# A deformable 3x3 convolution on eight cores: taps sampled from a transposed image strip by strip, and weighted afterwards

## The chip, the cores and the metric

The kernel runs on all 8 cores of one Trainium2 chip. A core has five engines that work side by side: TensorE (PE, its weight loads shown apart as PEld), VectorE (DVE), ScalarE (ACT), GpSimd (POOL) and SyncE (SP), and 16 DMA engines. The metric is the device time of one execution in microseconds, that of the slowest core. Two cores share an image: core 2b + h computes the output channels 64h to 64h + 63 of image b. Nothing is exchanged between cores; what both halves need, both compute.

## The reference

The input x is 4 images of 128 channels, 128x128 pixels, float32. First, a small attention over the channels of the last 32x32 patch (up to four layers, ended by an F-test) replaces that patch. Then:

```python
xd = relu(group_norm(conv1x1(x, w1), g1, b1))      # 128 -> 32 channels
offset1 = conv3x3(xd, w_off)                       # 18 channels: dy, dx per tap
out1 = deform_conv(xd, offset1, w_def)             # below
out = out1 + xd
out = relu(group_norm(conv1x1(out, w3), g3, b3)) + x
...
py = gy + ky + dy
px = gx + kx + dx
...
sampled = corner(y0, x0, wy0 * wx0) + corner(y0, x0 + 1, wy0 * wx1) + corner(y0 + 1, x0, wy1 * wx0) + corner(y0 + 1, x0 + 1, wy1 * wx1)
return jnp.einsum('bckhw,ock->bohw', sampled, w.reshape(w.shape[0], C, K * K))
```

A tap is thus a bilinear sample of xd at a position of its own, and the weight of a neighbour at distance d is max(0, 1 - |d|) in x times the same in y. The kernel takes the neighbours within one pixel of the undisturbed tap (offsets up to 1); a third phase, which both kernels skip by a branch unless an offset is larger than 1, covers the rest.

## The kernel before

**First phase** (`phase1`, L131): patches and attention, the 1x1 convolution to 32 channels with the statistics of its group norm, the first rows of xd. SyncE's queue loads x, GpSimd's own queue loads constants (`sel32`, `wz`, `woff`, `ident`).

**Second phase** (`phase2`): the image is cut into 8 strips (`CHUNKS`) of 16 rows (`ROWS`), a strip into 4 groups of 4 rows. TensorE's order is written out by `row_events` and `side_uses`; the other engines follow it through semaphores. The 128 pixels of an image row lie on 128 partitions.
- Offsets: `fill_side` "conv" (L1101) makes the 18 offsets of a strip and the xd that is added at the end; VectorE splits dx into three bf16 parts (`offsets`, L1200 and L1201), TensorE transposes them (L1106) into `pxrows`.
- Hats: for each tap of a group `positions` (L1118) multiplies `pxrows` by a 0/1 matrix, so that `ps_px` holds the distance of each source column (partition) to each of 512 sample positions; ScalarE takes the absolute value (L1030) into `dist`; VectorE (L1214) or GpSimd (L950) makes min(d, 1) - 1, the negative weight in x. `ON_DVE` and `ON_POOL` share out the taps.
- z: `fill_z` (L1078) multiplies each row of xd (split into two numbers, L984 and L934) by all nine tap weights; ScalarE copies it to `z` (L992, L993).
- Sampling: per row and tap one matmul (L1165) of the 128x128 hat by three rows of z, 96 columns. VectorE multiplies the 27 results of a row by the weights in y, `hy` (L1257, 480 and 384 columns), and sums them (`total`, L1222). GpSimd adds xd (`residual`, L943). TensorE turns the result (L1081) and forms its Gram matrix for the group norm (L1085); ScalarE keeps both (L1067, L999).
- Loads for later strips (`load_shifted`, L881; `xs`, L910) are issued by SyncE.

TensorE multiplies float32 in two passes over the columns, each a record of its own in the trace; bf16 takes one. Some matmuls in the first phase use a part of the array: `128*32` in the trace is a tile of 128 rows and 32 columns (L397, the 1x1 convolution, four column tiles), `32*32` a tile of 32 rows and columns (L462, the attention, row tile b with column tile b).

**Last phase** (`phase4`): the 1x1 convolution to 64 channels (L1524) with its group norm, whose statistics come from the Gram matrix (L1562 on), ReLU, the addition of x, and 16 stores of 256 KB.

## Time and profile before

| | us |
|---|---|
| three runs: median, lowest, highest | 707.34, 705.05, 709.49 |
| the profiled execution | 704.41 |
| its span, slowest of 8 cores (688.1 to 702.6) | 702.6 |
| busy PE, DVE | 589.2 (84%), 545.5 (78%) |
| busy ACT, POOL | 343.7 (49%), 265.2 (38%) |

The span is the time between the first and the last instruction on the slowest core; 1.8 us of the execution lie outside it. Busy shares are means over phases of different make. The granted clock of TensorE ("PEclk") is given as a share of 2.4 GHz.

### The profile page before, as it was taken

How to read it: one execution, taken by the hardware profiler on the slowest of the kernel's cores; microseconds unless marked ns; L12 is line 12 of the kernel's file. 1: busy time of each engine (PE TensorE's matmuls, PEld its weight loads, DVE VectorE, ACT ScalarE, POOL GpSimd, SP SyncE). 2: the span in 40 equal slices, each digit the busy share in tenths (PEclk: the TensorE clock that was granted, in tenths of full speed). 3: DMA queues.
4: the chain of work that ended last, by engine and by line, in shares of the span. 5: the costliest groups of instructions: out<-in, count | busy, mean ns of one | idle time of the engine just before them, and what ended most of it. 6: DMA issues, size and time to landing. Idle time of an engine off the chain costs nothing. (4 is left out here: it accounts for less than half of the span.)

```text
span 702.6 us, 13492 instructions; the slowest of 8 cores (688.1 to 702.6 us)
## 1 busy us (share of the span) xinstructions
PE 589.2 (84%) x5157; PEld 491.7 (70%) x5157; DVE 545.5 (78%) x920; ACT 343.7 (49%) x791; POOL 265.2 (38%) x190
## 2 busy tenths in 40 slices
PE   1778989647989799989989989989989999569555
PEld 0234434224779799988988989989989989569433
DVE  0344665467565969999999999999999999948924
ACT  0202312105654656766666658658567656324014
POOL 5100040001223654646556556646555544234000
PEclk9988768666766959989999989989989998858959
DMA  8969999700680600300419310121030000000037
GB/s 248 286 177 313 282 276 294 179 0 1 141 157 2 117 0 1 57 2 16 72 31 195 68 31 21 40 48 38 17 72 16 2 2 1 0 1 1 0 70 240
DMA packets 45300, 61.79 MB, mean 88 GB/s; under 512 B 5107, under 2 KB 34995, under 8 KB 44720
## 3 DMA queue, kind: packets, MB, share of 16 engines
q1 hardware_dynamic: 44576, 59.98, 34.0%
...
q0 software_dynamic: 224, 0.54, 0.2%
q10 hardware_dynamic: 432, 0.37, 0.2%
...
## 5 line engine op out<-in xcount | busy, mean ns | idle before, releaser
L1165 PEld LDWEIGHTS ps_u<-z,hats 128*128 128x128 f32 x2304 | 353.9, 211 | 15.4 <-issue 3.5
L1165 PE MATMUL ps_u<-z,hats 128*128 128x96 f32 x2304 | 349.3, 289 | 3.5 <-DVE prod L1257 3.5
L950 POOL TENSOR_SCALAR hats<-dist 128x512 f32<-128x512 f32 x93 | 184.6, 1985 | 135.4 <-ACT dist L1030 93.1
L1222 DVE TENSOR_REDUCE conv<-prod 128x32 f32<-128x864 f32 x128 | 210.0, 1641 | 0.0
L1030 ACT ACTIVATE dist<-ps_px 128x512 f32<-128x512 f32 x288 | 166.3, 595 | 61.8 <-PE ps_px L1118 56.2
L1257 DVE TENSOR_TENSOR prod<-ps_u,hy 128x480 f32<-128x480 f32 (+1 forms) x256 | 142.7, 598 | 10.7 <-PE ps_u L1165 9.6
L1118 PE MATMUL ps_px<-pxrows,sel 66*128 66x512 bf16 x288 | 120.7, 419 | 20.0 <-POOL hats L950 11.8
L1214 DVE TENSOR_SCALAR hats<-dist 128x512 f32<-128x512 f32 x195 | 91.4, 503 | 36.8 <-ACT dist L1030 36.3
L993 ACT ACTIVATE z<-ps_z 128x288 f32<-128x288 f32 x126 | 51.6, 410 | 39.1 <-PE ps_z L1078 38.5
L1118 PEld LDWEIGHTS ps_px<-pxrows,sel 66*128 66x128 bf16 x288 | 37.0, 129 | 29.6 <-issue 21.9
L1078 PE MATMUL ps_z<-wzq,xq 128*128 128x288 f32 x126 | 51.0, 405 | 1.9 <-ACT z L993 1.8
L397 PE MATMUL ps_y<-xr,w_in 128*32 128x480 f32 x256 | 44.0, 723 | 4.3 <-issue 2.5
L1101 PEld LDWEIGHTS ps_side<-woff,shifted 96*128 96x128 f32 x320 | 44.4, 204 | 0.0
L1101 PE MATMUL ps_side<-woff,shifted 96*128 96x150 f32 (+2 forms) x320 | 43.6, 295 | 0.0
L943 POOL TENSOR_TENSOR o<-conv,offs 128x128 f32<-128x128 f32 x32 | 19.6, 611 | 54.5 <-issue 36.3
L521 DVE BATCH_NORM_STATS2 y2stat<-ps_y 128x6 f32<-128x480 f32 x32 | 21.1, 658 | 23.3 <-PE ps_y L397 23.1
...
L416 PE MATMUL ps_k<-patch,proj 128*32 128x512 f32 x32 | 18.7, 717 | 15.6 <-DMA others<-in_patches 15.6
L999 ACT ACTIVATE gram<-ps_side 32x32 f32<-32x32 f32 x132 | 24.8, 188 | 13.8 <-PE ps_side L1085 12.0
L934 POOL TENSOR_TENSOR xq<-xs,xq 64x512 fp32r<-64x512 f32 x16 | 20.8, 1300 | 24.8 <-ACT xq L984 24.0
L329 ACT ACTIVATE xres<-ps_y 128x256 f32<-128x256 f32 x16 | 6.2, 384 | 48.6 <-PE ps_y L406 48.6
L934 POOL TENSOR_TENSOR xq<-xres,xq 64x512 fp32r<-64x512 f32 x12 | 15.5, 1288 | 37.6 <-ACT xq L984 37.3
...
## 6 DMA issues: line engine op xcount, KB each, us to landing
...
xs<-xd_padded SPq DMA_DIRECT2D x64, 64.0 KB, 2.1
...
```

What stands on the lines that cost most here:

```text
L397: mm = nc.tensor.matmul(ps_y2[IMG[b], h, 0:UNIT], wf, xr[:, j, b, h * UNIT:(h + 1) * UNIT], start=True, stop=True)
L934: in_turn(nc.gpsimd.tensor_tensor(xq[2 * IC:, t % 2, rows, :], piece_of(t, n)[2 * IC:], xq[2 * IC:, t % 2, rows, :], ALU.subtract), low_re ...
L950: in_turn(nc.gpsimd.tensor_scalar(hats[:, group % 2, k, :, :].rearrange("p r w -> p (r w)"), dist[:, (TAPS * group + k) % DISTS, :], 1.0, ...
L993: nc.scalar.activation(z[:, (t + 1) % 2, :, row, :], made, ACT.Copy).then_inc(z_drained, 1)
L1030: nc.scalar.activation(dist[:, q % DISTS, :], ps_px[:, q % 2, :], ACT.Abs).then_inc(px_drained, 1)
L1078: nc.tensor.matmul(z_bank(n)[:, 0:TAPS * IC], xq[:, (t + 1) % 2, row, :], wzq[:, :], start=True, stop=True).then_inc(z_filled, 1)
L1101: mm = nc.tensor.matmul(ps_side[:, OFFS * lo:OFFS * hi + OFFS], shifted[:, HALO - 1 + half * n + r, :], woff[:, lo - r + 2:hi - r + 3, :]. ...
L1118: nc.tensor.matmul(ps_px[:, q % 2, :], sel[:, k, :], pxrows[:, group // GROUPS % 2, GROUP * g:GROUP * g + GROUP, :].rearrange("p r w -> p ...
L1165: mm = nc.tensor.matmul(ps_u[:, i % 2, k // SPLITAT, n * K * IC:(n + 1) * K * IC], hats[:, g % 2, k, r, :], z[:, t % 2, k, i + ky:i + ky + ...
L1214: nc.vector.tensor_scalar(hats[:, group % 2, k, :, :].rearrange("p r w -> p (r w)"), dist[:, (TAPS * group + k) % DISTS, :], 1.0, -1.0, AL ...
L1222: nc.vector.tensor_reduce(conv[:, g % 2, r, :], prod[:, i % 2, :, :].rearrange("p m o -> p o m"), AX.X, ALU.add).then_inc(row_summed, 1)
L1257: done = nc.vector.tensor_tensor(prod[:, i % 2, lo:hi, :], ps_u[:, i % 2, bank, 0:(hi - lo) * IC].rearrange("p (m o) -> p m o", o=IC), ove ...
```

## The change

The second phase is rewritten, and the other phases are fitted to it.
- The pixels of a strip now lie along the free axis. Four windows of 32 columns, which overlap by 4, take the four quarters of the partitions: 16 rows x 28 output columns each, and the 16 columns at the right edge are shared out in groups of 4 rows, so that a tile has 512 columns. SyncE loads the windows of xd (`load_strips`, 8 DMAs a strip), VectorE transposes them in blocks of 32x32 into `xT` (`turn`, one instruction of 896 columns).
- The offsets (`fill` "conv", four column tiles) come out in that layout. GpSimd cuts them into three bf16 parts (`cut`, four steps), and 8 DMAs (`place_cuts`) put them on the partitions that the position matmuls read.
- Per tap two position matmuls (`offsets`: x and y), three passes of ScalarE (`distance`, `fall`), one clamp and three products of VectorE (`triangle`, `weigh`) into `planes`, and one negation on GpSimd (`positive`), all over 128x512.
- `sample` multiplies 32x32 blocks of `xT` by `planes`: each of the four row tiles writes the column tile of the same number (`TURN` is zero everywhere), one group of rows after the other, for three taps (a row of the 3x3) at a time and in two halves; what was sampled in 32 channels is copied by ScalarE (`keep`), and only then multiplied by the tap weights (`add_taps`, a 128x128 block diagonal) and summed in PSUM. VectorE adds xd (`add_up`).
- The 1x1 convolution to 64 channels (`fill` "h") and the statistics of its group norm (`count`) move into the loop; the last phase keeps the normalisation, the addition of x and the stores, now 32 of 128 KB.
- The first phase loads `wbd` and larger tables on GpSimd's queue instead of `wz` and `woff`, and no longer rounds its last rows for z.

```diff
+WINDOW = 32
+STRIDE = WINDOW - 4
+MAIN = ROWS * STRIDE
+EDGE = W - 4 * STRIDE
+EDGE_FROM = W - WINDOW + HALO
+EDGE_ROWS = GROUP + 4
+XW = (ZROWS + EDGE_ROWS) * WINDOW
+XW_SETS = 3
+PLANE_SETS = 3
+BLOCKS = [("main", 0, 6), ("main", 6, 11), ("main", 11, 16), ("rest", 0, 4)]
+PAIRS = ((0, 1), (2, 3))
+TURN = (0, 0, 0, 0)
+HCHUNK = ROWS * W // 2
+LAST_LOADS = 4
+CONV_STEP = lambda t: 0 if t else 1
+H_STEP = 2 * K + 2
+CUT_AT = {5: (0, 1), 6: (2, 3)}
+CUT_LATER = lambda t: 0 if t else 1
+REACH_AT = 5
+TURN_AT = 7
+ADD_AT = TAPS + 5
...
-                for dst, src in ((ident[:, :], a["ident"]), (sel32[:, :, :], a["sel"]), (wz[:, :], a["wz4"]), (woff[:, :, :], a["woff_rows"])):
...
+                for dst, src in ((sel32, a["sel"]), (fixed, a["fixed"]), (w36[:, :, :], a["w36"]), (wbd[:, :, :, :], a["wbd"])):
...
+                def load_strips(t):
+                    if t >= XW_SETS:
+                        sp.wait_ge(sums_ready, t - XW_SETS + 1)
+                    row = t * ROWS + PADROWS - HALO
+                    for q in range(4):
+                        line = slice(IC * q, IC * q + IC)
+                        for at, first_row, rows, col in ((0, row, ZROWS, STRIDE * q + 1 - HALO), (ZROWS * WINDOW, row + GROUP * q, EDGE_ROWS, EDGE_FROM + 1)):
+                            place = first_row * PW + col
+                            sp.dma_start(xw[line, t % XW_SETS, at:at + rows * WINDOW].rearrange("p (r j) -> p r j", j=WINDOW),
+                                         pattern(xdp[:, place:place + 1], (PW, rows), (1, WINDOW))).then_inc(xw_loaded[t % XW_SETS], 16)
+                def place_cuts(t):
+                    sp.wait_ge(cut_step, CUTS * (t + 1))
+                    if t >= 2:
+                        sp.wait_ge(y_filled, TAPS * (t - 1))
+                    for to, first in ((pxd, 0), (pyd, TAPS)):
+                        for q in range(4):
+                            line = WINDOW * q
+                            sp.dma_start(to[line:line + SPLIT * TAPS, t % 2, :],
+                                         cuts[line + first:line + first + TAPS, :, :].rearrange("p n w -> p (n w)")).then_inc(px_loaded, 16)
...
+                def positive(s):
...
+                    in_turn(nc.gpsimd.tensor_scalar(hatp[:, s % 2, :], hat[:, s % 2, :], -1.0, 1.0, ALU.mult, ALU.mult), hatp_ready, s + 1)
...
+                def cut(t, stage):
...
+                    if stage == 0:
+                        pool.wait_ge(side_drained, number("conv", 0, t))
+                        at_least(pool, px_loaded, 16 * PLACED * t)
+                        in_turn(nc.gpsimd.tensor_copy(cuts[:, 0, :], x36[:, :]), cut_step, number_)
+                    elif stage == 1:
+                        in_turn(nc.gpsimd.tensor_tensor(left[:, :], x36[:, :], cuts[:, 0, :], ALU.subtract), cut_step, number_)
+                    elif stage == 2:
+                        in_turn(nc.gpsimd.tensor_copy(cuts[:, 1, :], left[:, :]), cut_step, number_)
+                    else:
+                        in_turn(nc.gpsimd.tensor_tensor(cuts[:, 2, :], left[:, :], cuts[:, 1, :], ALU.subtract), cut_step, number_)
...
-                def hat(group, k):
...
-                    in_turn(nc.gpsimd.tensor_scalar(hats[:, group % 2, k, :, :].rearrange("p r w -> p (r w)"), dist[:, (TAPS * group + k) % DISTS, :],
-                                                    1.0, -1.0, ALU.min, ALU.add), *hats_made(group, k))
...
+                def distance(s):
+                    act.wait_ge(d_filled, s + 1)
+                    at_least(act, hat_ready, s - 1)
+                    nc.scalar.activation(away[:, s % 2, :], ps_d[:, :], ACT.Abs).then_inc(away_ready, 1)
+                def fall(s):
+                    act.wait_ge(y_filled, s + 1)
+                    at_least(act, planes_ready, s - 1)
+                    nc.scalar.activation(ydown[:, s % 2, :], ps_y[:, :], ACT.Copy)
+                    nc.scalar.activation(ady[:, s % 2, :], ps_y[:, :], ACT.Abs).then_inc(y_ready, 1)
+                def keep(n):
+                    act.wait_ge(v_filled, n + 1)
+                    at_least(act, taps_added, n - 1)
+                    for g in PAIRS[n % 2]:
+                        done = nc.scalar.activation(vs[:, V_AT[g]:V_AT[g + 1]], ps_v[:, g, 0:K * WIDTHS[g]], ACT.Copy)
...
+                        for ky in range(K):
+                            for q in range(4):
+                                mm = nc.tensor.matmul(bank[WINDOW * q:WINDOW * q + WINDOW, 0:MAIN], w36[:, ky, :],
+                                                      shifted[:, HALO - 1 + ky:HALO - 1 + ky + ROWS, STRIDE * q:STRIDE * q + STRIDE],
...
+                        pe.wait_ge(sums_ready, t + 1)
+                        for ph in range(2):
+                            b = 2 * ph + n
+                            target = bank[OWN * ph:OWN * ph + OWN, :].rearrange("p (r w) -> p r w", w=W)
+                            for q in range(4):
+                                nc.tensor.matmul(target[:, :, STRIDE * q:STRIDE * q + STRIDE], w3[:, q, :], sums[:, GROUP * b * STRIDE:GROUP * (b + 1) * STRIDE],
+                                                 start=(q == 0), stop=False, skip_group_check=True)
+                            mm = nc.tensor.matmul(target[:, :, W - EDGE:], w3[:, b, :], sums[:, MAIN:], start=False, stop=True, skip_group_check=True)
...
+                def offsets(s):
+                    t, k = divmod(s, TAPS)
+                    pe.wait_ge(px_loaded, 16 * PLACED * (t + 1))
+                    at_least(pe, away_ready, s)
+                    nc.tensor.matmul(ps_d[:, :], sel2[:, 0, k, :], pxd[:, t % 2, :], start=True, stop=True).then_inc(d_filled, 1)
+                    at_least(pe, y_ready, s)
+                    nc.tensor.matmul(ps_y[:, :], sel2[:, 1, k, :], pyd[:, t % 2, :], start=True, stop=True).then_inc(y_filled, 1)
+                def add_taps(n):
+                    u, pair = divmod(n, 2)
+                    t, ky = divmod(u, K)
+                    pe.wait_ge(v_kept, n + 1)
+                    if ky == 0 and pair == 0:
+                        at_least(pe, sums_ready, t)
+                    for g in PAIRS[pair]:
+                        for kx in range(K):
+                            mm = nc.tensor.matmul(ps_sum[:, SUM_AT[g]:SUM_AT[g + 1]], wbd[:, TURN[g], K * ky + kx, :],
+                                                  vs[:, V_AT[g] + kx * WIDTHS[g]:V_AT[g] + (kx + 1) * WIDTHS[g]],
+                                                  start=(ky == 0 and kx == 0 and g == 0), stop=False, skip_group_check=True)
+                    mm.then_inc(taps_added, 1)
+                def sample(n):
+                    u, pair = divmod(n, 2)
+                    t, ky = divmod(u, K)
+                    pe.wait_ge(planes_ready, K * (u + 1))
+                    pe.wait_ge(turned, t + 1)
+                    at_least(pe, v_kept, n - 1)
+                    steps = []
+                    for g in PAIRS[pair]:
+                        kind, i0, i1 = BLOCKS[g]
+                        steps.append([(g, r) for r in range(i0 + ky, i1 + ky + 2)])
+                    for g, r in (step for one in steps for step in one):
+                        kind, i0, i1 = BLOCKS[g]
+                        width, base, at = (STRIDE, 0, 0) if kind == "main" else (EDGE, MAIN, ZROWS * WINDOW)
+                        top = r - HALO - ky
+                        lo, hi = max(0, i0 - top), min(K - 1, i1 - 1 - top)
+                        out = ps_v[:, g, 0:K * WIDTHS[g]].rearrange("p (k w) -> p k w", k=K)[:, :, (top + lo - i0) * width:(top + hi + 1 - i0) * width]
+                        for q in range(4):
+                            part = slice(WINDOW * q, WINDOW * q + WINDOW)
+                            quad = (q + TURN[g]) % 4
+                            moving = pattern(planes[part, u % PLANE_SETS, 0, lo, base + (top + lo) * width:base + (top + lo) * width + 1],
+                                             (K * BANK, K), (BANK + width, hi - lo + 1), (1, width))
+                            mm = nc.tensor.matmul(out[IC * quad:IC * quad + IC], xT[part, t % 2, at + r * WINDOW:at + (r + 1) * WINDOW], moving,
+                                                  start=(r == i0 + ky), stop=False, skip_group_check=True)
...
+                for n in range(STEPS):
+                    for s in taps_at(n)[:1]:
+                        offsets(s)
+                    if n >= 2:
+                        add_taps(n - 2)
+                    for use in uses(n):
+                        fill(use)
+                    for s in taps_at(n)[1:]:
+                        offsets(s)
+                    sample(n)
...
-                    nc.vector.tensor_reduce(conv[:, g % 2, r, :], prod[:, i % 2, :, :].rearrange("p m o -> p o m"), AX.X, ALU.add).then_inc(row_summed, 1)
...
+                def triangle(s):
+                    dve.wait_ge(away_ready, s + 1)
+                    at_least(dve, hatp_ready, s - 1)
+                    at_least(dve, planes_ready, s - 1)
+                    nc.vector.tensor_scalar(hat[:, s % 2, :], away[:, s % 2, :], 1.0, -1.0, ALU.min, ALU.add).then_inc(hat_ready, 1)
...
+                def weigh(s, a):
+                    u, kx = divmod(s, K)
+                    target = planes[:, u % PLANE_SETS, kx, a, :]
+                    if a == 0:
+                        dve.wait_ge(hatp_ready, s + 1)
+                        nc.vector.scalar_tensor_tensor(target, ydown[:, s % 2, :], 0.0, hatp[:, s % 2, :], ALU.max, ALU.mult).then_inc(planes_ready, 1)
+                    elif a == 1:
+                        nc.vector.scalar_tensor_tensor(target, ady[:, s % 2, :], -1.0, hat[:, s % 2, :], ALU.add, ALU.mult)
...
+                        nc.vector.scalar_tensor_tensor(target, ydown[:, s % 2, :], 0.0, hat[:, s % 2, :], ALU.min, ALU.mult)
...
+                    nc.vector.transpose(xT[:, t % 2, :], xw[:, t % XW_SETS, :]).then_inc(turned, 1)
```

TensorE, inside a strip. Before, matmuls of the sampling (`ps_u`) alternate with those of the next hats (`ps_px`), of z and of the results (`ps_side`):
```order
L1118 MATMUL ps_px<-pxrows,sel 128x512
L1165 MATMUL ps_u<-z,hats 128x96 x2
L1078 MATMUL ps_z<-wzq,xq 128x288
L1165 MATMUL ps_u<-z,hats 128x96
L1081 MATMUL ps_side<-ident,o 128x128
L1165 MATMUL ps_u<-z,hats 128x96 x8
L1078 MATMUL ps_z<-wzq,xq 128x288
L1165 MATMUL ps_u<-z,hats 128x96
L1085 MATMUL ps_side<-o 128x128
```
Now, at the start of a strip, with the semaphores that each waits for: the positions of a tap, the adds of the half set before, the projection of the strip before, the next sampling (its first rows):
```order
L1022 MATMUL ps_d<-pxd,sel 128x512 [waits away_ready,px_loaded]
L1024 MATMUL ps_y<-pyd,sel 128x512 [waits y_ready2]
L1034 MATMUL ps_sum<-vs,wbd 128x140 [waits v_kept]
L1034 MATMUL ps_sum<-vs,wbd 128x140 x2
L1034 MATMUL ps_sum<-vs,wbd 128x64 x3
L1013 MATMUL ps_side<-sums,w3r 64x4x28 [waits sums_ready2,side_drained]
L1013 MATMUL ps_side<-sums,w3r 64x4x28 x3
L1015 MATMUL ps_side<-sums,w3r 64x4x16
L1013 MATMUL ps_side<-sums,w3r 64x4x28 x4
L1015 MATMUL ps_side<-sums,w3r 64x4x16
L1060 MATMUL ps_v<-planes,xT 32x3x28 [waits v_kept,turned,planes_ready]
L1060 MATMUL ps_v<-planes,xT 32x3x28 x3
```
The position matmul that needs the next strip's cuts (`px_loaded`) stands ahead of the adds, the projection and the sampling.

VectorE, inside a strip. Before, multiplications and sums of a row with a few hats:
```order
L1222 TENSOR_REDUCE conv<-prod 128x32
L1214 TENSOR_SCALAR hats<-dist 128x512 x2
L1257 TENSOR_TENSOR prod<-ps_u,hy 128x480
L1257 TENSOR_TENSOR prod<-ps_u,hy 128x384
L1222 TENSOR_REDUCE conv<-prod 128x32
```
Now the clamp and the three products of a tap, with a transposition at one place of a strip:
```order
L1106 SCALAR_TENSOR_TENSOR planes<-ydown,hat 128x512 [waits v_filled,y_ready2,hat_ready2]
L1100 SCALAR_TENSOR_TENSOR planes<-ady,hat 128x512
L1090 TENSOR_SCALAR hat<-away 128x512 [waits planes_ready,hatp_ready,away_ready]
L1098 SCALAR_TENSOR_TENSOR planes<-ydown,hatp 128x512 [waits hatp_ready]
L1114 STREAM_TRANSPOSE xT<-xw 128x896 [waits v_filled,xw_loaded1]
```
The operations on `ps_u` and `prod` are gone, and each plane waits for ScalarE or GpSimd.

GpSimd, inside a strip. Before, hats with the splits of xd and the addition of the residual:
```order
L950 TENSOR_SCALAR hats<-dist 128x512
L943 TENSOR_TENSOR o<-conv,offs 128x128
L950 TENSOR_SCALAR hats<-dist 128x512
L934 TENSOR_TENSOR xq<-xs,xq 64x512
L950 TENSOR_SCALAR hats<-dist 128x512 x2
```
Now the four cut steps of the next strip's offsets between two negations:
```order
L901 CAST cuts<-x 128x512 [waits px_loaded,side_drained,hatp_ready]
L903 TENSOR_TENSOR left<-x,cuts 128x512 [waits cut_step]
L892 TENSOR_SCALAR hatp<-hat 128x512 [waits planes_ready,hat_ready2,cut_step]
L905 CAST cuts<-left 128x512 [waits hatp_ready]
L907 TENSOR_TENSOR cuts<-left,cuts 128x512 [waits cut_step]
L892 TENSOR_SCALAR hatp<-hat 128x512 [waits planes_ready,hat_ready2,cut_step]
```
The third and fourth cut step stand behind the negation that waits for VectorE's clamp (`hat_ready2`).

## Rows read from the trace of the kernel before

**Rows 1.** Stages: stretch, us; busy PE PEld DVE ACT POOL (records); clock, DMA share, GB/s.
```profile
0.00:164.90 164.90, 115.47 (x1718) 51.55 (x1718) 79.92 (x215) 34.08 (x70) 20.94 (x35) 0.80 0.73 219
164.90:183.00 18.10, 15.10 (x61) 9.40 (x62) 15.74 (x27) 12.41 (x23) 3.51 (x1) 0.69 0.22 46
183.00:272.00 89.00, 80.91 (x502) 76.39 (x502) 60.27 (x96) 51.86 (x120) 38.87 (x25) 0.75 0.40 73
272.00:667.00 395.00, 358.04 (x2740) 342.06 (x2739) 376.69 (x558) 234.43 (x563) 201.56 (x130) 0.92 0.17 33
...
674.60:702.60 28.00, 18.48 (x136) 11.60 (x136) 12.91 (x25) 9.84 (x9) 0.00 (x0) 0.80 0.69 193
```
**Rows 2.** VectorE by line: busy us, mean ns; idle us before them, and its releaser.
```profile
L1222 DVE TENSOR_REDUCE conv<-prod 128x32 f32<-128x864 f32 x128 | 210.0, 1641 | 0.0
L1214 DVE TENSOR_SCALAR hats<-dist 128x512 f32<-128x512 f32 x195 | 91.4, 503 | 36.8 <-ACT dist L1030 36.3
L1257 DVE TENSOR_TENSOR prod<-ps_u,hy 128x480 f32<-128x480 f32 x128 | 83.3, 651 | 10.7 <-PE ps_u L1165 9.6
L1257 DVE TENSOR_TENSOR prod<-ps_u,hy 128x384 f32<-128x384 f32 x128 | 69.7, 545 | 0.0
```
**Rows 3.** ScalarE by line.
```profile
L1030 ACT ACTIVATE dist<-ps_px 128x512 f32<-128x512 f32 x288 | 166.3, 595 | 61.8 <-PE ps_px L1118 56.2 <-POOL hats L950 1.1 <-DVE hats L1214 0.3
```
**Rows 4.** GpSimd by line.
```profile
L950 POOL TENSOR_SCALAR hats<-dist 128x512 f32<-128x512 f32 x93 | 184.6, 1985 | 135.4 <-ACT dist L1030 93.1 <-issue 33.9 <-POOL hats L950 3.0
L934 POOL TENSOR_TENSOR xq<-xs,xq 64x512 fp32r<-64x512 f32 x16 | 20.8, 1300 | 24.8 <-ACT xq L984 24.0
```
**Rows 5.** TensorE in order of time, first phase: start, duration, records joined.
```profile
60.13 1.20 PE L397 MATMUL ps_y<-xr,w_in 128*32 128x480 f32 x8
```
**Rows 6.** The attention's L462 alone by stretch: PE and PEld busy, clock, DMA.
```profile
57.00:68.00 11.00, 2.53 (x213) 2.22 (x213) 0.81 0.98 325
89.80:90.80 1.00, 1.00 (x124) 0.99 (x111) 0.81 0.99 326
```
**Rows 7.** TensorE in order of time, inside a later strip.
```profile
420.69 0.38 PE L1118 MATMUL ps_px<-pxrows,sel 66*128 66x512 bf16 x1
420.92 0.80 PE L1165 MATMUL ps_u<-z,hats 128*128 128x96 f32 x6
421.56 0.38 PE L1118 MATMUL ps_px<-pxrows,sel 66*128 66x512 bf16 x1
```
**Rows 8.** Two stretches of that strip, columns as in the first group.
```profile
413.00:420.00 7.00, 7.00 (x35) 6.81 (x34) 7.00 (x11) 3.22 (x8) 3.74 (x3) 0.52 0.00 0
420.00:430.00 10.00, 10.00 (x86) 9.49 (x85) 9.34 (x15) 9.31 (x22) 6.05 (x5) 1.00 0.12 26
```
**Rows 9.** SyncE in order of time: four DMA issues.
```profile
450.74 1.73 SPq L910 DMA_DIRECT2D xs<-xd_padded  x4
```
**Rows 10.** DMA: one queue (packets, MB, share), one line's issues (median us to landing).
```profile
q0 software_dynamic: 224, 0.54, 0.2%
...
xs<-xd_padded SPq DMA_DIRECT2D x64, 64.0 KB, 2.1
```
**Rows 11.** TensorE at the stand of a later strip (idle before it).
```profile
411.71 0.61 PE L1106 MATMUL ps_side<-identb,parts 128*29 128x128 bf16 x8 [1.87 <-DVE parts L1206]
```
**Rows 12.** All engines in order of time, between second and last phase.
```profile
669.22 0.79 ACT L999 ACTIVATE gram<-ps_side 32x32 f32<-32x32 f32 x4 [0.89 <-PE ps_side L1085]
...
674.67 0.37 DVE L1562 TENSOR_REDUCE gsum<-gram 128x32 f32<-128x128 f32 x1 [7.90 <-PEq L1470]
```
**Rows 13.** GpSimd and VectorE in order of time, at two places.
```profile
406.65 1.92 POOL L950 TENSOR_SCALAR hats<-dist 128x512 f32<-128x512 f32 x1
406.78 0.69 DVE L1200 SCALAR_TENSOR_TENSOR hy<-hy 128x144 f32<-128x144 f32 x1
...
570.99 1.92 POOL L950 TENSOR_SCALAR hats<-dist 128x512 f32<-128x512 f32 x1 [3.46 <-ACT dist L1030]
571.82 0.35 DVE L1200 SCALAR_TENSOR_TENSOR hy<-hy 128x144 f32<-128x144 f32 x1
```

903 lines of the change are left out of this document (328 added, 575 removed).

## The prediction, before any run

> **What bounds the kernel now.** I read the stages first, then the costliest groups of each engine, then single stretches. The table by stage [rows 1] splits the span: 164.9 us of first phase, 18 us of entry, 89 us for the first strip of 16 rows, 395 us for the seven strips behind it (56.4 us a strip, the last one slower), and 28 us of last phase. In the 395 us VectorE is busy for 377 us and TensorE for 358 us. So VectorE sets the pace and TensorE stands just behind it. VectorE's time is in four groups [rows 2]: the sum over 27 terms (210 us), the two multiplications (83.3 and 69.7 us), and its share of the hats (91.4 us); together 454 us. The question is therefore not what TensorE alone costs, but which engine is slowest per strip when both lists of work are replaced.
>
> **The change, part by part.** All of the per-pixel work on VectorE goes: the multiplications, the 27-term sums and the hats. What comes is costed per strip, engine by engine, from the nearest rows.
>
> *VectorE.* Each tap of each strip gets one clamp and three two-operand products, all 128x512. The clamp is the old hat operation, 0.50 us in the mean [rows 2]. The products have no row of their size; the two multiplications give a line through 480 columns (0.651 us) and 384 columns (0.545 us) [rows 2], so 0.69 us at 512. That is 3 x 0.69 + 0.50 = 2.57 us a tap, 23.1 us for nine. Per strip come one transposition of 896 columns (1.2 to 1.7 us; the 864-column sum takes 1.64), two statistics, a maximum and the addition of the residual, some 4.5 us together. Sum 27.6 us, half of now.
>
> *ScalarE.* Three passes over 128x512 per tap at 0.595 us [rows 3] are 16.1 us, copies of the sampled values 5.8 us, the rest 1.8 us: 24 us a strip. *GpSimd.* One negation per tap of the form that takes 1.985 us [rows 4] and four steps that cut the offsets into three parts, two at about 1.30 us [rows 4] and two casts at less: 22 us a strip. Neither is near 50 us.
>
> *TensorE.* Here everything rests on one figure, the cost of a column. Four matmuls in four column tiles, two passes each of 480 columns, took 1.20 us together [rows 5], at a granted clock of 0.81 [rows 6]. Taking off 0.16 us of drain (the 0.38 us of a bf16 matmul against its 0.23 us to the next start [rows 7]) leaves 0.52 us a pass, 1.08 ns a column, 0.88 ns at the full 2.4 GHz. The bf16 matmul of 512 columns, 0.23 us at a granted clock of 1.00 [rows 7, 8], is half of that per column, which fits. All four tiles ran in the time of one. That four *row* tiles do so as well is seen in the attention, whose 32x32 matmuls use row tile b and column tile b: 124 records start in 1.00 us at 0.81 [rows 6], 8 ns each, where 32 columns of one pass need 34 ns. So four overlap, and their weight loads hide.
> - Sampling: per set of three taps 4,608 columns in each of four diagonal tiles, two passes: 4,608 x 2 x 0.88 ns = 8.1 us, 24.3 us a strip. I take the four tiles as fully overlapped.
> - Adding the taps: twelve matmuls a set of 168, 140, 140 and 64 columns three times each. The narrow ones are paced by their 128-column weight load, 0.107 us (six starts from 420.92 to 421.56 [rows 7]). 3 x 2 x (0.148 + 0.123 + 0.123 + 0.107) = 3.0 us, 9.0 us a strip.
> - Positions: 18 bf16 matmuls at 0.23 us, 4.1 us. Offsets: 3 x 2 x 512 x 0.88 ns = 2.7 us, in four column tiles. The last projection, now inside the loop: 3.6 us if its two halves follow each other, 1.8 us if they overlap; I take 2.7.
> - Changes of tile shape, five a set, with a drain and an uncovered weight load: nothing to 0.4 us each, taken as 0.25, 3.75 us a strip.
>
> Sum: 24.3 + 9.0 + 4.1 + 2.7 + 2.7 + 3.75 = 46.5 us a strip.
>
> *A wait that comes in.* The offsets of the next strip now go through GpSimd and eight DMAs to become the operand of the position matmuls. The last cut steps stand on GpSimd's queue behind the negation of the next-to-last tap. From that tap's position matmul: 0.4 us matmul, 0.6 us ScalarE, 0.5 us clamp, 1.9 us negation, some 2.1 us of cuts, then eight issues on SyncE at 0.43 us each (four in 1.73 us [rows 9]) and 2.1 us to landing [rows 10]: about 11 us, 12 with the hand-overs. TensorE covers it with one half set, position pair, adds, projection and the larger sampling block: 0.5 + 1.6 + 1.4 + 0.5 + 4.9 + 1 = 9.9 us. So it stands for some 2.2 us in each strip (zero to 3.5), and its queue holds everything behind that matmul: the adds, the projection and the sampling. A stand of this length has a second price. At 411.7 TensorE had stood for 1.87 us [rows 11], and from 413 to 420 the granted clock was 0.52 [rows 8], the lower level. Seven microseconds at half speed cost 3.4 us. I take it once a strip, as now. That gives 46.5 + 2.2 + 3.4 = 52.1 us a strip, TensorE-bound.
>
> SyncE's strips for later (eight DMAs of 128-byte rows) and the residual's loads stand ahead of the eight DMAs on its queue; they are released about 3 us before the half set begins and need some 5 us to issue, so they are gone before the cuts are ready.
>
> *First phase.* GpSimd's queue now loads 2.7 MB of constants (the sizes of the arrays) beside the patches and x, instead of 0.54 MB [rows 10]; at the 219 GB/s of this stage [rows 1] the extra is up to 10 us, of which I take 5 as delay. Two roundings and two ScalarE passes leave its end, 2 us. So 168 us instead of 164.9 (163 to 173).
>
> *Entry.* VectorE's two passes over x, the offsets at the lower clock (5 us), four cuts, eight DMAs, then three taps through ScalarE, VectorE and GpSimd, and only then the first sampling: 2 + 5 + 1 + 4 + 5.5 + 10 = 28 us, plus 3 us of cold clock, where now 18 us pass. The slow first strip (89 us) is then gone, as rows of z are no longer made ahead.
>
> *End.* After the last sampling: copy, adds, residual, two projections with their copies, 10 us. The branch between the phases stays 4.7 us (670.0 to 674.7 [rows 12]). The last phase loses its matmuls but keeps 4 MB of output, now in 32 DMAs instead of 16, at 0.43 us an issue: 26 us (24 to 28) instead of 28.
>
> Sum: 168 + 31 + (8 x 52.1 - 8.3 for the last strip, which has no next one) + 10 + 4.7 + 26 + 1.8 us outside the span = 650 us, against the 704.4 us of the profiled execution. The median of the runs, 707.3 us, lies 0.4% above that, within the spread of its three runs, so I leave 650.
>
> **Rivals.** The change becomes slower than before when a strip takes more than 59 us (54 us spread over eight).
>
> *The clock (slower).* Sampling keeps one quarter of the array at work in each instant. 42.8 us of the strip are columns, and they stretch with the clock. In the loop before, the mean granted clock is 0.92 [rows 1]. If the level that is granted falls to 1.2 GHz through the sampling, the strip is 85.6 + 3.75 = 89 us and the kernel 948 us; the sign turns at a mean clock of 0.79 (42.8/0.79 + 5 = 59). At the 0.81 of the first phase [rows 6] it would be 57.6 us and 694 us. For it: no long stretch here shows diagonal tiles alone. Against: the loop before keeps 1.00 whenever TensorE does not stand [rows 8]. Chance of slower by this, 8%.
>
> *Row tiles take turns (slower).* The attention's four row tiles write four different banks, those of the sampling one bank. If they cannot do that together, sampling is 97 us a strip and the kernel about 1,235 us. Against: four column tiles write one bank together [rows 5], and here too each tile has partitions of its own. 6%. The Trainium skill states this rule (TensorEngine Tiling (Array Packing), Restrictions and Gotchas): different row tiles cannot reach the same PSUM bank at once. No row here shows row tiles in one bank; by that rule the time would be this rival's.
>
> *VectorE and GpSimd exclude each other.* A two-operand product that began 0.13 us after a negation-like GpSimd operation took 0.69 us, and 0.35 us where that operation had been running for 0.83 us [rows 13]. So GpSimd holds VectorE up only in its first half microsecond; I take 0.5 us a tap, which leaves VectorE at 32 us a strip. If it were for the whole 1.9 us, a tap would be 2.57 + 1.9 = 4.5 us, a strip 48 us with the rest and the cut steps, as much as TensorE's own, and the cuts would come later: 56 us a strip, 681 us. 12%. The Trainium skill (SBUF — State Buffer, SBUF: two separate sides) calls the shared port pair an exclusive lock held for the full instruction, which would be this rival; the 0.35 us row speaks against the full length.
>
> *No stand, no fall of the clock.* If the cuts arrive in time, 46.5 us a strip: 611 us. 16%.
>
> **How the numbers follow.** Forecast 650 us, 54%; what is left, 4%, is a mixture near no change. The uncertain terms (projection and tile changes 4 us a strip either way, first phase 5) add 30 us each way, so 8 in 10 lie between 595 and 712, which leaves out the two rivals far above. A measurement of this kernel tells about 1% from no change. Faster by over 1%: 0.82; within: 0.04; slower: 0.14.
>
> **What the profile after would show.** Right: TensorE busy nearly throughout the loop, VectorE at half to two thirds, strips of 50 to 54 us, groups of four sampling records starting within some 10 ns, one stand a strip before a position matmul that ends with a DMA. Wrong: sampling records one after another, a granted clock near 0.5 in the sampling, VectorE busy over 90% of the loop, or a stand before sampling that ends with VectorE's planes.

## The result and the profile after

The changed kernel takes 626.9 us (median of four executions, 622.2 to 630.0) against 706.2 us (704.2 to 709.5) for the kernel before: a ratio of 0.887, 95% interval 0.880 to 0.894. The prediction was 650 us, its range 595 to 712. The profiled execution took 626.5 us, its span 624.5. Here and below, executions in which the cores of one die ran longer than the others, at a lower granted clock, are left out; of the five of the kernel with the strip loads moved that leaves two.

The page after, busy time by engine, and TensorE's granted clock in 40 slices of the span:

```profile
PE 481.4 (77%) x8469; PEld 329.1 (53%) x8520; DVE 311.4 (50%) x584; ACT 210.7 (34%) x426; POOL 126.8 (20%) x132
...
PEclk9989886866555778999999997998998999999955
```

VectorE has gone from 78% of the span to 50%. The stages of core 0, with the columns of [rows 1]: first phase, entry until the first sampling, eight strips, the end of the second phase, the branch, the last phase; the last row is one strip without a stand.

```profile
0.00:167.70 167.70, 113.82 (x1721) 50.77 (x1722) 79.51 (x212) 34.83 (x72) 18.20 (x27) 0.83 0.73 226
167.70:198.60 30.90, 11.78 (x63) 3.19 (x64) 14.22 (x22) 10.18 (x19) 6.89 (x8) 0.50 0.71 137
198.60:581.00 382.40, 348.63 (x6628) 268.52 (x6677) 201.61 (x317) 152.16 (x315) 101.71 (x97) 0.94 0.20 40
581.00:589.20 8.20, 6.55 (x68) 6.17 (x64) 1.45 (x3) 1.34 (x3) 0.00 (x0) 1.00 0.01 2
589.20:597.00 7.80, 0.00 (x1) 0.00 (x1) 1.60 (x4) 0.60 (x1) 0.00 (x0) 0.75 0.03 6
597.00:624.50 27.50, 0.58 (x2) 0.50 (x2) 13.02 (x28) 11.60 (x17) 0.00 (x0) 0.50 0.66 153
478.60:522.30 43.70, 42.59 (x845) 32.95 (x851) 26.65 (x42) 20.25 (x42) 13.92 (x13) 1.00 0.12 30
```

Before, the strips took 89 + 395 us [rows 1]; now 382.4 + 8.2. That is 93 us less. The entry gives 13 us back, and the first phase 3. In the strip of the last row TensorE is busy for 42.6 of 43.7 us and VectorE for 26.7, where VectorE stood at 377 of 395 us before: the bound has moved from VectorE to TensorE.

The costliest groups after, which answer to [rows 2 to 4] (busy us, mean ns, idle before):

```profile
L892 POOL TENSOR_SCALAR hatp<-hat 128x512 f32<-128x512 f32 x72 | 72.2, 1003 | 267.7 <-DVE hat L1090 236.7
L1090 DVE TENSOR_SCALAR hat<-away 128x512 f32<-128x512 f32 x72 | 31.5, 438 | 169.7 <-ACT away L940 169.7
L940 ACT ACTIVATE away<-ps_d 128x512 f32<-128x512 f32 x72 | 43.3, 601 | 185.8 <-remote 185.3
...
L1106 DVE SCALAR_TENSOR_TENSOR planes<-ydown,hat 128x512 f32<-128x512 f32 x72 | 63.9, 887 | 0.9 <-ACT ady L946 0.6
```

And TensorE in order of time, one half set of the sampling of each kind, answering to [rows 5, 7]:

```profile
478.56 3.33 PE L1060 MATMUL ps_v<-planes,xT 32*32 32x84 f32 x104
482.05 0.38 PE L1024 MATMUL ps_y<-pyd,sel 128*128 128x512 bf16 x1 [0.16 <-issue]
482.27 1.73 PE L1034 MATMUL ps_sum<-vs,wbd 128*128 128x168 f32 x12
483.84 0.38 PE L1022 MATMUL ps_d<-pxd,sel 128*128 128x512 bf16 x1
484.05 0.38 PE L1024 MATMUL ps_y<-pyd,sel 128*128 128x512 bf16 x1
484.36 4.90 PE L1060 MATMUL ps_v<-planes,xT 32*32 32x84 f32 x120
```

A set of three taps is 4.90 + 3.33 = 8.23 us of sampling. Four records start within 20 ns, each on its own row tile.

### The profile page after: what moved, and what is told of

It reads as the page before. It is cut to its first block and busy times, and to the rows that moved or that the text cites. A ratio compares the mean times of both kernels' runs of the same rounds, so it can differ in the third digit from the quotient of the medians.

```text
span 624.5 us, 19085 instructions; the slowest of 8 cores (613.6 to 624.5 us)
## 1 busy us (share of the span) xinstructions
PE 481.4 (77%) x8469; PEld 329.1 (53%) x8520; DVE 311.4 (50%) x584; ACT 210.7 (34%) x426; POOL 126.8 (20%) x132
## 5 line engine op out<-in xcount | busy, mean ns | idle before, releaser
L1060 PE MATMUL ps_v<-planes,xT 32*32 32x252 f32 (+5 forms) x5376 | 204.0, 306 | 0.0
L1060 PEld LDWEIGHTS ps_v<-planes,xT 32*32 32x32 f32 x5376 | 145.6, 108 | 61.8 <-issue 9.0
L892 POOL TENSOR_SCALAR hatp<-hat 128x512 f32<-128x512 f32 x72 | 72.2, 1003 | 267.7 <-DVE hat L1090 236.7
L1090 DVE TENSOR_SCALAR hat<-away 128x512 f32<-128x512 f32 x72 | 31.5, 438 | 169.7 <-ACT away L940 169.7
L940 ACT ACTIVATE away<-ps_d 128x512 f32<-128x512 f32 x72 | 43.3, 601 | 185.8 <-remote 185.3
L1034 PEld LDWEIGHTS ps_sum<-vs,wbd 128*128 128x128 f32 x576 | 86.5, 210 | 7.6 <-issue 1.5
L1034 PE MATMUL ps_sum<-vs,wbd 128*128 128x140 f32 (+2 forms) x576 | 85.9, 305 | 0.0
L1106 DVE SCALAR_TENSOR_TENSOR planes<-ydown,hat 128x512 f32<-128x512 f32 x72 | 63.9, 887 | 0.9 <-ACT ady L946 0.6
L1100 DVE SCALAR_TENSOR_TENSOR planes<-ady,hat 128x512 f32<-128x512 f32 x72 | 57.6, 800 | 0.0
L1098 DVE SCALAR_TENSOR_TENSOR planes<-ydown,hatp 128x512 f32<-128x512 f32 x72 | 49.2, 683 | 7.4 <-POOL hatp L892 7.4
L946 ACT ACTIVATE ady<-ps_y 128x512 f32<-128x512 f32 x72 | 44.1, 612 | 0.0
L423 PE MATMUL ps_k<-patch,proj 128*32 128x512 f32 x32 | 17.9, 690 | 18.3 <-DMA others<-in_patches 18.3
```

The costliest lines, as they stand in the source:

```text
L892: in_turn(nc.gpsimd.tensor_scalar(hatp[:, s % 2, :], hat[:, s % 2, :], -1.0, 1.0, ALU.mult, ALU.mult), hatp_ready, s + 1)
L940: nc.scalar.activation(away[:, s % 2, :], ps_d[:, :], ACT.Abs).then_inc(away_ready, 1)
L946: nc.scalar.activation(ady[:, s % 2, :], ps_y[:, :], ACT.Abs).then_inc(y_ready, 1)
L1034: mm = nc.tensor.matmul(ps_sum[:, SUM_AT[g]:SUM_AT[g + 1]], wbd[:, TURN[g], K * ky + kx, :], vs[:, V_AT[g] + kx * WIDTHS[g]:V_AT[g] + (kx ...
L1060: mm = nc.tensor.matmul(out[IC * quad:IC * quad + IC], xT[part, t % 2, at + r * WINDOW:at + (r + 1) * WINDOW], moving, start=(r == i0 + ky ...
L1098: nc.vector.scalar_tensor_tensor(target, ydown[:, s % 2, :], 0.0, hatp[:, s % 2, :], ALU.max, ALU.mult).then_inc(planes_ready, 1)
```

## The experiments

All times are medians; the kernel before took 704 to 710 us beside them. As a second measure, less disturbed by the first phase (whose end moves between 157 and 171 us from core to core and run to run), I give the **loop** of core 0: from the first sampling record to the end of the last matmul of the projection, 390.6 us in the changed kernel.

### The strip loads behind the cuts

TensorE stands once a strip, in six strips for 4.7, 5.8, 3.0, 3.7, 3.5 and 2.7 us, before the position matmul that needs the next strip's cuts. GpSimd, SyncE (SPq) and TensorE at the third of them:

```profile
313.76 1.64 POOL L907 TENSOR_TENSOR cuts<-left,cuts 128x512 bf16<-128x512 f32 x1
313.81 4.11 SPq L834 DMA_DIRECT2D xw<-xd_padded  x8
...
317.96 1.18 SPq L865 DMA_DIRECT2D xres<-in_xown  x2
...
319.25 3.34 SPq L845 DMA_DIRECT2D pxd<-cuts  x4
...
322.63 3.20 SPq L845 DMA_DIRECT2D pyd<-cuts  x4
...
327.72 0.64 PE L1024 MATMUL ps_y<-pyd,sel 128*128 128x512 bf16 x1 [2.96 <-DMA pyd<-cuts]
```

The last cut step ends at 315.4, but SyncE has just let go the strip loads (they wait for `sums_ready`), with two loads of the residual behind them, and the cut DMAs start 3.9 us later. Each then takes 0.8 us to issue.

```diff
                     place_cuts(t + 1)
                     if t + 2 <= LAST:
                         load_shifted(t + 2)
-                    if t + 3 <= LAST:
-                        load_strips(t + 3)
+                    if t and t + 2 <= LAST:
+                        load_strips(t + 2)
```

> The eight loads of a later strip are issued behind the next eight cut DMAs instead of ahead of them. Theory (SyncE's queue makes the stand): in the changed kernel the strip loads wait for the addition of xd and are let go at 313.8 us, 2 us before the cuts are ready at 315.4, so the cut DMAs start only at 319.25; without that TensorE's stands in strips 1 to 5 (5.8, 3.0, 3.7, 3.5, 2.7 us) fall below 0.5 us, and the falls of the clock behind them (about 2 us each) go too: 595 to 605 us. Rival (GpSimd's cut steps and the eight issues of 0.8 us set it): the stands stay within 1 us of what they are, 620 to 628 us.

Measured: 591.8 us (two executions, 591.0 and 592.5), a little less than expected. The stands of strips 1 to 5 are gone, that of strip 0 (6.3 us) and the one in the last strip (3.4) remain; the loop is 362.0 us, 28.6 less. The stands that are gone make 18.7 us of that; most of the rest is the clock, of which 0.98 is granted in the mean of the loop instead of 0.94. The strip's cuts and their DMAs now:

```profile
296.28 1.63 POOL L907 TENSOR_TENSOR cuts<-left,cuts 128x512 bf16<-128x512 f32 x1
...
297.94 3.34 SPq L845 DMA_DIRECT2D pxd<-cuts  x4
301.32 3.20 SPq L845 DMA_DIRECT2D pyd<-cuts  x4
304.56 1.56 SPq L823 DMA_DIRECT2D shifted<-xd_padded  x3
```

The first cut DMA follows 0.03 us behind the last cut step. SyncE's queue made these stands; the rival, that cuts and issues alone set them, falls.

### TensorE kept busy in the stand

```diff
+                    at_least(pe, away_ready, s)
+                    if t and k == 0:
+                        for _ in range(14):
+                            nc.tensor.matmul(ps_d[:, :], sel2[:, 0, 0, :], sel2[:, 0, 0:4, :], start=True, stop=True)
                     pe.wait_ge(px_loaded, 16 * PLACED * (t + 1))
-                    at_least(pe, away_ready, s)
```

> Fourteen bf16 matmuls of 512 columns (about 3.1 us) whose result is overwritten run on TensorE just ahead of the position matmul that waits for the cut DMAs. Theory (the clock falls because TensorE stood): where the stand was under about 3.5 us the granted clock stays at 1.00 behind it, about 2 us saved in each of four to six strips, 612 to 620 us. Rival (the clock falls in the burst of loads that moves at the same moment, DMA share over 1): 0.50 is still seen behind the stand, and the time is 626 to 632 us.

Measured: 617.4 us (614.5 to 618.9), ratio to before 0.875 (0.868 to 0.882); loop 382.3 us. Stretches around a stand, first of the changed kernel, then of this one (the stand is filled until 312.3):

```profile
324.70:327.70 3.00, 0.06 (x4) 0.13 (x2) 0.00 (x0) 0.00 (x0) 0.00 (x0) 0.86 0.21 29
327.70:330.00 2.30, 2.28 (x10) 2.19 (x10) 1.40 (x3) 2.04 (x5) 0.83 (x1) 0.50 0.93 205
330.00:332.00 2.00, 2.00 (x23) 1.93 (x23) 1.24 (x2) 0.43 (x2) 0.10 (x1) 0.93 1.27 230
332.00:336.00 4.00, 3.84 (x111) 3.13 (x111) 0.00 (x0) 0.64 (x2) 0.00 (x0) 1.00 0.09 16
```

```profile
308.00:312.30 4.30, 4.12 (x45) 1.94 (x38) 0.16 (x1) 0.00 (x0) 0.00 (x0) 1.00 0.21 42
312.30:315.00 2.70, 2.64 (x23) 2.44 (x25) 1.58 (x3) 2.21 (x5) 0.93 (x1) 1.00 1.11 235
315.00:317.00 2.00, 2.00 (x47) 1.64 (x47) 1.06 (x2) 0.85 (x2) 0.00 (x0) 1.00 0.88 162
```

The burst of loads is the same (DMA share 1.11, 235 GB/s), the clock is 1.00 in it. So the fall to 0.50 comes from the stand, not from the loads. Filling the stands is worth 8.3 us in the loop of core 0. That core of the changed kernel had also been granted only 0.81 for some 40 us of its loop, which this run's was not; cores 6 and 7, which had not been at 0.81 in the loop in either kernel, gain 7.5 and 4.4 us.

### One product made twice

```diff
                     weigh(s, 2)
+                    nc.vector.scalar_tensor_tensor(wbd[:, 1, 4 * (s % 2):4 * (s % 2) + 4, :].rearrange('p k m -> p (k m)'), ady[:, s % 2, :], -1.0, hat[:, s % 2, :], ALU.add, ALU.mult)
                     weigh(s, 1)
```

> VectorE makes one of the three products of each tap twice, the copy into an unused place: 72 more operations of about 0.65 us, 47 us. Theory (TensorE sets the pace of the loop, VectorE is half idle): the time stays within 4 us of that of the changed kernel (some 2 us of it in the entry), 626 to 631 us. Rival (VectorE's chain to the planes sets it): 640 to 672 us.

Measured: 621.5 us in one execution (a little below the range of the theory), loop 387.7 us. Some 47 us more of VectorE's time cost nothing in the loop. VectorE is not the bound of the changed kernel.

### The reduction over partitions at the end

In the last strip TensorE stands for 3.3 us at 540.4. GpSimd's reduction holds it, with the negation behind it and VectorE behind that:

```profile
533.89 0.55 POOL L920 PARTITION_ALL_REDUCE farall<-farmax  x1 [5.77 <-issue]
...
541.16 1.81 POOL L892 TENSOR_SCALAR hatp<-hat 128x512 f32<-128x512 f32 x2 [6.72 <-issue]
541.81 0.69 DVE L1098 SCALAR_TENSOR_TENSOR planes<-ydown,hatp 128x512 f32<-128x512 f32 x1 [7.41 <-POOL hatp L892]
...
543.74 0.39 PE L1024 MATMUL ps_y<-pyd,sel 128*128 128x512 bf16 x1 [3.30 <-ACT ady L946]
```

```diff
-                    elif k == 1:
+                    elif k == TAPS - 1:
                         last_done()
                         pool.wait_ge(far_max, 1)
```

> The reduction over partitions on GpSimd in the last strip is moved behind the last negation. Theory: it holds GpSimd for some 7 us, and the negation queued behind it makes VectorE idle for 7.4 us and TensorE for 3.3 us at 540 us; the stand goes and the time falls by 3 to 4 us, to 622 to 624 us. Rival (the last strip is late for its own loads): the stand stays, 626 to 628 us.

Measured: 626.6 us (624.8 to 630.6), ratio 0.891 (0.880 to 0.902). The stand is gone and the loop is 384.0 us, 6.6 less, but the time is not shorter. The theory of the stand held, that of the gain did not: TensorE's stand in the entry has grown from 14.5 to 20.2 us. The last experiment shows why.

### Column tiles and the order of the groups

Three kernels take apart what the change states of its sampling: each row tile always writes one column tile, groups of rows in sequence.

```diff
-TURN = (0, 0, 0, 0)
+TURN = (0, 1, 0, 1)
```

> In the second and the fourth group of rows each row tile writes the column tile of its neighbour (TURN = 0, 1, 0, 1); the adds take the weights that fit. Theory (the columns that stream through the four tiles set the sampling): the half sets stay at 4.90 and 3.33 us and the time within 1%. Rival (a row tile that changes its column tile costs a drain of the array): at least 0.15 us longer for each of 48 half sets, 7 us or more in the loop.

```diff
-                    for g, r in (step for one in steps for step in one):
+                    for g, r in (one[n] for n in range(max(map(len, steps))) for one in steps if n < len(one)):
```

> The two groups of rows of a half set take turns row step by row step, so that successive matmuls write two banks of PSUM instead of one group after the other. Theory (columns set the sampling): half sets stay at 4.90 and 3.33 us within 0.1 us. Rival (four tiles that write one bank wait for each other): the half sets become at least 10% shorter, 7 to 20 us less in all.

The third has both edits:

> Both edits together: the groups of a half set write different column tiles (TURN = 0, 1, 0, 1) and take turns row step by row step. Theory (a row tile can feed two column tiles at the same time; one tile takes a column in 0.84 ns, and in the run with TURN alone the records of the two groups overlap for 0.35 us where one group follows the other): the half sets fall from 4.90 and 3.33 us to about 2.6 and 1.8, sampling from 24.7 to about 13 us a strip, and the loop is then bound by the chain through ScalarE, VectorE, GpSimd and the cut DMAs: 530 to 575 us. Rival (the overlap is only the filling and draining of the array at a change of tile): half sets of 4.55 us and not less than 4.2, 605 to 620 us.

TensorE's half sets, first with other column tiles, then with groups in turns, then with both:

```profile
473.95 3.16 PE L1060 MATMUL ps_v<-planes,xT 32*32 32x84 f32 x104
482.42 4.55 PE L1060 MATMUL ps_v<-planes,xT 32*32 32x84 f32 x120
```

```profile
494.85 4.90 PE L1060 MATMUL ps_v<-planes,xT 32*32 32x84 f32 x120
501.54 3.33 PE L1060 MATMUL ps_v<-planes,xT 32*32 32x84 f32 x104
```

```profile
316.94 2.76 PE L1060 MATMUL ps_v<-planes,xT 32*32 32x84 f32 x120
...
321.57 2.34 PE L1060 MATMUL ps_v<-planes,xT 32*32 32x84 f32 x104
```

| | half sets, us | loop, us | time, us |
|---|---|---|---|
| changed kernel | 4.90, 3.33 | 390.6 | 626.9 |
| other column tiles | 4.55, 3.16 | 378.6 | 616.2 (one execution) |
| groups in turns | 4.90, 3.33 | 389.0 | 623.4 (one execution) |
| both | 2.76, 2.34 | 349.7 | 585.2 (581.6 to 588.0), ratio 0.825 (0.818 to 0.832) |

Other column tiles alone: both sides of my expectation missed, since the half sets became shorter, not equal and not longer. In turns alone: nothing, as the theory had it; two banks are no faster than one. Both: a set takes 5.10 us instead of 8.23. A row tile feeds two column tiles at the same time if matmuls for both stand near each other in the queue. The half set then takes the time of its larger group: 6 rows x 28 columns x 9 planes = 1,512 columns, two passes, at 0.844 ns a column (a pass of 252 columns starts 0.2125 us after the last) are 2.55 us, and 2.76 us with the filling and emptying. By the same working the larger group of the other half set (1,260 columns) needs 2.13 us and took 2.34; the expected 1.8 left the unequal groups out. In the Trainium skill (TensorEngine Tiling (Array Packing), Tiling Modes: Key Properties) tiles operate independently and can execute in parallel, which is what these runs show. The expected 530 to 575 us were missed: the stands before strips grew to 6.7 to 9.8 us, as TensorE now reaches them earlier.

### The tap weights loaded later

```diff
-                for dst, src in ((sel32, a["sel"]), (fixed, a["fixed"]), (w36[:, :, :], a["w36"]), (wbd[:, :, :, :], a["wbd"])):
+                for dst, src in ((sel32, a["sel"]), (fixed, a["fixed"]), (w36[:, :, :], a["w36"])):
...
-                for dst, src in ((w3[:, :, :], a["w3v"]), (same[:, :], a["same"]), (g3[:, :], a["g3"].unsqueeze(1)), (b3[:, :], a["b3"].unsqueeze(1))):
+                for dst, src in ((wbd[:, 0, :, :], a["wbd"][:, 0]), (w3[:, :, :], a["w3v"]), (same[:, :], a["same"]), (g3[:, :], a["g3"].unsqueeze(1)), (b3[:, :], a["b3"].unsqueeze(1))):
```

> The half of wbd that is used (0.59 MB) is loaded at the end of the first phase instead of 1.18 MB at its start. Theory (GpSimd's larger loads share the DMA engines with the patches): TensorE's stand for the patches falls from 18.3 us toward the 15.6 of the kernel before, the first phase is 1.5 to 3 us shorter, 623 to 626 us. Rival (the first phase is bound behind the patches, by x): no change, 625 to 629 us.

Measured: 621.2 us (619.5 to 623.8), ratio 0.876 (0.869 to 0.882). TensorE's stand for the patches is 17.9 us instead of 18.3, which is not the 2.7 us that the theory asked for. The time is a little below the range of the theory, but not for its reason: inconclusive as a gain. The share of these loads in the stand is at most a few tenths on this core.

### All together

```diff
+                act.wait_ge(cut_step, CUTS)
+                for q in range(4):
+                    line = WINDOW * q
+                    act.dma_start(pyd[line:line + SPLIT * TAPS, 0, :],
+                                  cuts[line + TAPS:line + 2 * TAPS, :, :].rearrange("p n w -> p (n w)")).then_inc(px_loaded, 16)
...
-                        for stage in CUT_AT.get(k - CUT_LATER(t), ()):
+                        for stage in (CUT_AT if t else {5: (0, 1, 2, 3)}).get(k - CUT_LATER(t), ()):
```

(SyncE leaves these four out; and 30 and 10 matmuls like those above run before strips 0 and 1.)

> Strip loads and the reduction moved as in the two kernels before, and for the first strip: its four cut steps stand together, half of its cut DMAs are issued by ScalarE, and TensorE runs 30 and 10 matmuls of no use in the stands before strips 0 and 1. Theory: against the kernel with the strip loads moved, 3.3 us for the reduction, 3 us for the queue at the entry, 3 us for the cuts of strip 1, and 3 to 5 us of clock: 578 to 586 us. Rival (the stands at the entry end with the chain of position, plane and transposition, not with DMAs): 588 to 595 us.

Measured: 588.7 us (584.7 to 589.7), ratio 0.830 (0.824 to 0.836), loop 351.2 us: a little above the range. The loop gained, the entry did not: 31.5 us. The cuts' eight DMAs were issued in 4.2 us instead of 7.9, but GpSimd began them late (the last experiment).

With the two edits of the sampling added:

> The two edits of the sampling together with those of the strip loads, the reduction and the entry. Theory: TensorE's own work is about 31 us a strip and VectorE's 27, the stands before strips are short since the strip loads no longer stand ahead of the cut DMAs: strips of 33 to 38 us instead of 43.7, 500 to 540 us. Rival (no overlap beyond the ends): 570 to 585 us.

Measured: 548.0 us (545.6 to 548.4), ratio 0.773 (0.765 to 0.780), loop 303.7 us. Slower than expected: a stand of 2.85 us stayed before six strips, for the cuts. So these were moved ahead:

```diff
-                        for stage in (CUT_AT if t else {5: (0, 1, 2, 3)}).get(k - CUT_LATER(t), ()):
+                        for stage in {4: (0, 1, 2, 3)}.get(k - 2 * CUT_LATER(t), ()):
```

> As the run with all edits, and the four cut steps of the next strip stand together behind the fifth negation instead of in two pairs behind the sixth and seventh. Theory: the stand that is left before each strip (2.85 us, ended by the DMA of the cuts, third and fourth cut step behind the seventh negation) goes, since the cuts are ready some 4 us earlier, and the fall of the clock with it: 4 us in each of six strips, 520 to 530 us against 548. Rival (four cut steps in a row hold the next negation back until the sampling waits for its planes): a stand before sampling takes its place, 540 to 555 us.

Measured: 526.5 us (525.5 to 531.0), ratio 0.745 (0.738 to 0.751), loop 289.0 us: 14.7 less, some 2.5 in each of six strips and not 4. On core 0 no stand of over 1.5 us is left in the loop but one of 2.9 us in strip 0:

```profile
194.80:475.70 280.90, 271.63 (x6688) 212.47 (x6687) 206.31 (x317) 151.97 (x315) 102.83 (x97) 0.99 0.26 55
```

### The first subtraction moved out of the entry

GpSimd's second cut step of the first strip, in the changed kernel and then with the reduction at the end:

```profile
174.68 1.14 POOL L903 TENSOR_TENSOR left<-x,cuts 128x512 f32<-128x512 f32 x1 [0.32 <-POOL cuts L901]
```

```profile
171.59 1.14 POOL L903 TENSOR_TENSOR left<-x,cuts 128x512 f32<-128x512 f32 x1 [7.25 <-issue]
```

```diff
-                for n in range(2):
-                    in_turn(nc.gpsimd.tensor_copy(pxd[:, n, :], fixed[:, :]))
+                in_turn(nc.gpsimd.tensor_copy(pxd[:, 0, :], fixed[:, :]))
+                in_turn(nc.gpsimd.tensor_tensor(pxd[:, 1, :], fixed[:, :], pyd[:, 1, :], ALU.subtract))
```

> As the run with the cuts together, and one of two copies that GpSimd makes in the first phase becomes a subtraction of zeros, so that its first two-operand subtraction no longer stands in the entry. Theory: in every kernel here whose reduction over partitions is GpSimd's last operation, GpSimd stands 7.1 to 7.2 us ahead of the first subtraction of the entry, and 0.3 us in the changed kernel, where a negation follows the reduction; what GpSimd reloads there is left over from the end of the execution before. Taken ahead into the first phase, where GpSimd has nothing to do for 60 us, the stand goes and the entry is 6 to 7 us shorter: 518 to 522 us. Rival (the stand belongs to the place in the program, not to the first subtraction): the stand stays in the entry, 525 to 530 us.

Measured: 521.1 us (519.5 to 526.1), ratio 0.738 (0.733 to 0.742), the fastest kernel here. GpSimd in the first phase and in the entry:

```profile
41.76 1.14 POOL L318 TENSOR_TENSOR pxd<-h_all,pyd 128x512 bf16<-128x512 f32 x1 [12.51 <-issue]
...
167.36 0.61 POOL L903 CAST cuts<-x 128x512 bf16<-128x512 f32 x1 [63.88 <-ACT x L934]
168.05 1.15 POOL L905 TENSOR_TENSOR left<-x,cuts 128x512 f32<-128x512 f32 x1
```

The stand has gone with the first subtraction, into a stretch where nothing waits, and is longer there (12.51 us). The entry is 27.5 us on core 0 instead of 31.5, and 27.4 to 28.1 on the eight cores instead of 31.0 to 34.2: less than the expected 6 to 7 on some of them. So the stand belongs to the first subtraction that GpSimd meets, not to the place in the program. On core 0 all four kernels whose reduction comes last show 7.1 to 7.25 us there, the changed kernel 0.32. In the changed kernel it was paid behind the reduction in the last strip (6.72 us); with the reduction last, in the entry. The traces hold two records of GpSimd's sequencer, MODIFY_POOL_CONFIG, at the start of each of these stands: at 164.36 and 164.40 us ahead of the subtraction at 171.59, and in the changed kernel at 528.08 and 528.11 ahead of the reduction (5.77 us) and at 534.22 and 534.25 ahead of the negation behind it. The same two stand ahead of the changed kernel's first subtraction (174.56 and 174.59), which waits 0.32 us all the same. So the stand comes with such a change, but not with every one. That it is a reload of code, and that the next execution pays for the one before, is argued, not shown.

## Why the prediction was right, and which of its steps missed

| term of the sum | predicted, us | profiled, us |
|---|---|---|
| first phase | 168 | 167.7 |
| entry | 31 | 30.9 |
| eight strips | 408.5 | 382.4 |
| end of the second phase | 10 | 8.2 |
| branch | 4.7 | 7.8 |
| last phase, and outside the span | 27.8 | 29.5 |

The profiled end stops with the last matmul; up to the last copy and its statistics, where the prediction ends it, it took 9.5 us, the branch 5.4.

**First phase and entry.** That these two rows agree is in part luck. The first phase ends between 157 and 171 us in the kernels here, so the 5 us put down for the larger constants can't be read from 167.7, and taking 1.18 MB of these constants away from there changed TensorE's stand for the patches by only 0.4 us. In the entry the eight cut DMAs took 7.9 us to issue where 8 x 0.43 = 3.4 were put down; other terms were too large by as much.

**The bound.** Right: the loop went from VectorE's pace to TensorE's. VectorE has 26.7 us a strip (27.6 predicted), and 47 us more of it cost nothing.

**The column.** Right, with two small errors that cancel: 0.88 ns from [rows 5, 7] gave 8.1 us a set, measured 8.23. A column takes 0.844 ns, which makes 7.78 us, and the sum left out the filling and emptying of the two half sets, some 0.22 us each. The adds take 9.0 us a strip, as predicted. All four row tiles overlap: four records start within 20 ns and write one bank, and two banks in turns are no faster. So the rival that the row tiles take turns did not come about. The Trainium skill's rule on banks (TensorEngine Tiling (Array Packing), Restrictions and Gotchas), by which different row tiles can't reach one bank at once, does not hold in these runs.

**Changes of tile shape.** Missed; 3.75 us a strip was the mis-sized term. The strip without a stand takes 43.7 us; less 24.7 for sampling, 9.0 for adds, 3.0 for offsets and 3.3 for the projection, whose halves follow each other and take 1.66 us each (2.7 predicted), 3.7 us are left for the positions and all changes of shape, where 4.1 + 3.75 were put down. One half of the projection, up to the next position:

```profile
511.75 1.04 PE L1013 MATMUL ps_side<-sums,w3r 128*64 128x112 f32 x10
...
513.41 0.39 PE L1022 MATMUL ps_d<-pxd,sel 128*128 128x512 bf16 x1
```

So the changes cost nothing of their own, beside the filling and emptying of six half sets, 1.3 us a strip, which stand in the 24.7. All of TensorE's own work together is 2.8 us a strip less than forecast, some 22 us in eight strips.

**The stand.** Its place was right, its cause half so. The step that failed is "they are gone before the cuts are ready" of the strip loads: they were released 1.6 us before the cuts were ready, and SyncE issued them first. The cuts were earlier than predicted, since the negation takes 1.0 us in the mean and not the 1.985 of the clamp [rows 4], and their DMAs later, since each takes 0.8 us to issue and not the 0.43 of [rows 9]. The stands add up to 23.3 us in six strips and 3.3 in the last: 3.3 us a strip, predicted 2.2.

**The clock.** The mechanism was right, as the filled stand shows. Its size was not: behind the six stands 0.50 was granted for 2.6 to 5.2 us and not for 7. TensorE was busy for 20.6 us of these stretches; if all of that stretches with the clock, half is lost, 10.3 us or 1.7 a stand, where 3.4 were put down. Two losses stand beside it that the forecast did not have: 5.4 us at 0.50 that lasted from the entry into the first strip (2.7 us), and 0.81 for most of the 43 us behind them (6.5 us). TensorE behind the first stand, 8 us later, and behind the second (stretch, us, busy PE, clock, DMA share, GB/s):

```profile
227.90:230.00 2.10, 2.07 (x9) 0.50 1.11 255
...
236.00:238.00 2.00, 2.00 (x13) 0.81 0.00 0
...
279.90:282.00 2.10, 2.07 (x9) 0.50 1.17 256
```

In all that is 19.5 us on this core, by the same estimate, where 3.4 in each of seven strips, 24, were forecast.

**The total.** 650 against 627 is closer than its terms. The strips were forecast 26 us too long: TensorE's work by 22 and the clock by 5, while the stands took 11 us more than forecast. The other 10 are, by a rough count, work that the row does not hold: the offsets and first positions of the first strip (3 and 2 us) stand in the entry, the last adds and the last projection (3 us each) in the end.

**Rivals.** The clock stayed at 0.94 in the mean of the strips, the row tiles overlapped, and no stand of TensorE of over 1 us in the loop waits for VectorE's planes but the one that the reduction made. Of the rival that VectorE and GpSimd exclude each other the mechanism came about, for whole instructions (last section), but not the price: with a negation of 1.0 us VectorE's 26.7 us a strip hold the waiting and stay far below TensorE's 43.7. "No stand", put at 611 us, is what moving the strip loads brings: some 592 us.

**What I did not ask.** I took the time of one column tile per row tile as that of the array. [Rows 6] already showed 32x32 tiles in parallel, and a list of which tiles of the array stand idle in the sampling, 12 of 16, would have led to the two-column order, which alone takes 42 us off (626.9 to 585.2).
